# Gated cross-attention and mixture of experts: first pair's second batch in 32-bit products, masks once per bank, warm-up products first

## The edit

For the second batch of the first pair (`whole(0, r)` for rings 4 to 7), the weighted scores stay in 32 bits and are multiplied with 32-bit values in one product instead of three; the 32-bit values lie in the tile that later holds the low half of `B1`. Those rings have no `c_high` and no `low_part`, and that batch no `value_low`. The mask is written into an argument bank only for the first ring that uses it in a pair; later rings add the difference of heads (`steps`, four small operations more in the constants) to what the bank holds. Ten calls of two warm-up products stand in front of the first transposes, and others are moved. The lists of all engines are put in a new order, that of the weight splits among them (the lists below go to the middle of the first pair's scores; behind it they are changed in the same way). Cut to its core:

```diff
+    WHOLE = (1,)
...
-        head_of = sb("head_of", [H3, 2, HB], BF16)
+        head_of = sb("head_of", [H3, 4, HB], BF16)
...
-        c_lo = either("c_lo", [(m, r) for m in range(NP) for r in range(8)])
+        c_lo = either("c_lo", [(m, r) for m in range(NP) for r in range(8) if m > 0 or r // 4 not in WHOLE])
...
-        NINIT = 15
+        NINIT = 15 + len(WHOLE)
+        BIASED = ()
...
+        wide_values = [b1w[b][:, 0:2 * NH * (DH + 1)].bitcast(F32).rearrange("p (h e) -> p h e", h=NH) for b in range(2)]
...
+        def whole(m, r):
+
+            return m == 0 and r // 4 in WHOLE
...
+        SPLIT = [(m, r) for m in range(NP) for r in range(8) if not whole(m, r)]
...
+                for b in WHOLE:
+                    pool.memset(wide_values[b][:, :, DH:DH + 1], 1.0).then_inc(c_pool.sem, 1)
+                pool.wait_ge(c_pool.sem, 9 + len(WHOLE))
                 pool.affine_select(out=ident[:, :], in_=ident[:, :], compare_op=ALU.not_equal, fill=1.0, base=0,
...
             constants()
+            centring()
             rstd(0, 0, 0)
             rstd(0, 0, 1)
-            centring()
             scaled_sums(0, 0)
...
                 act.wait_ge(c_d.sem, c_d.at(m, r + 1))
-                if r >= 4:
-                    act.wait_ge(av_p.sem, av_p.at(m, r // 2 - 1))
-                elif m > 0:
-                    act.wait_ge(av_p.sem, av_p.at(m - 1, r // 2 + 3))
+                earlier_users = [(a, k) for a, k in SPLIT if (a, k) < (m, r) and k % 4 == r % 4]
+                if earlier_users:
+                    a, k = earlier_users[-1]
+                    act.wait_ge(av_p.sem, av_p.at(a, k // 2 + 1))
...
-                act.activation(vaug[0][:, b, :, 0:DH], heads(H[b][:, :]), ACT.Copy).then_inc(vc_h.sem, 1)
+                dst = wide_values[b] if n == 0 and b in WHOLE else vaug[0][:, b]
+                act.activation(dst[:, :, 0:DH], heads(H[b][:, :]), ACT.Copy).then_inc(vc_h.sem, 1)
...
             gate_loads()
+            key_high(0)
             query_high(0, 0)
-            key_high(0)
             query_high(0, 1)
-            value_high(0, 0)
+            weights("down0a")
             tanh_gates()
             table("natural_log_exp_and_others")
             softplus(0)
+            rstd(1, 0, 0)
+            value_high(0, 0)
+            turned(0)
             value_high(0, 1)
-            turned(0)
-            weights("down0a")
-            rstd(1, 0, 0)
             rstd(1, 0, 1)
+            query(1, 0)
             weights("up0a")
-            em_exp(0)
-            query(1, 0)
+            weights("a1")
             decay_exp(0, 0)
             decay_exp(0, 1)
+            em_exp(0)
             c_high(0, 0)
             decay_exp(0, 2)
+            decay_exp(0, 3)
             c_high(0, 1)
-            decay_exp(0, 3)
             c_high(0, 2)
             decay_exp(0, 4)
             decay_exp(0, 5)
             c_high(0, 3)
             evacuate(0, 0)
+            decay_exp(0, 6)
             query(1, 1)
-            c_high(0, 4)
-            c_high(0, 5)
-            decay_exp(0, 6)
             evacuate(0, 1)
             decay_exp(0, 7)
             query_high(1, 0)
+            squares(0, 0)
+            weights("up0b")
             evacuate(0, 2)
-            c_high(0, 6)
-            c_high(0, 7)
             key_high(1)
-            squares(0, 0)
+            query_rest(1, 0)
...
                     prior = divmod(8 * m + r - 4, 8)
-                    dve.wait_ge(c_hi.sem, c_hi.at(prior[0], prior[1] + 1))
-                    dve.wait_ge(*c_lo.done(*prior))
+                    if whole(*prior):
+                        dve.wait_ge(av_p.sem, av_p.at(prior[0], prior[1] // 2 + 1))
+                    else:
+                        dve.wait_ge(*high_scores(*prior))
+                        dve.wait_ge(*c_lo.done(*prior))
...
+                steps = head_of[:, :, :].rearrange("k i (b c q) -> k i b c q", b=2, q=4)
+                for i in range(2):
+
+                    a, z = steps[:, i], steps[:, 1 - i]
+                    dve.wait_ge(c_dve.sem, 5)
+                    tt(steps[:, 2 + i, :, :, 2:4], a[:, :, :, 2:4], z[:, :, :, 0:2], ALU.add).then_inc(c_dve.sem, 1)
+                    tt(steps[:, 2 + i, 1, :, 0:2], a[:, 1, :, 0:2], z[:, 0, :, 2:4], ALU.add).then_inc(c_dve.sem, 1)
...
             constants()
+            centring()
             first_stats(0, 0)
+            gate_weights(0)
             moments(0, 0, 0)
             first_stats(0, 1)
             moments(0, 0, 1)
+            gate_weights(1)
             query(0)
+            gate_weights(2)
             query(1)
+            key_low(0)
             query_low(0, 0)
-            key_low(0)
             query_low(0, 1)
-            gate_weights(0)
-            centring()
-            gate_weights(1)
-            gate_weights(2)
-            value_low(0, 0)
+            first_stats(1, 0)
+            moments(1, 0, 0)
             gates(0)
             gate_size(0)
-            first_stats(1, 0)
+            first_stats(1, 1)
             log_forget(0)
-            moments(1, 0, 0)
-            first_stats(1, 1)
+            moments(1, 0, 1)
             running(0)
-            value_low(0, 1)
+            value_low(0, 0)
+            offset(1, 0, 0)
             maxima(0)
             part(0, 0)
-            moments(1, 0, 1)
             remainder(0, 0)
             part(0, 1)
+            offset(1, 0, 1)
             remainder(0, 1)
-            offset(1, 0, 0)
+            em_arg(0)
             part(0, 2)
-            em_arg(0)
             weights("up0a")
...
-                mm(four, identb[:, :], future[:, :].unsqueeze(1).to_broadcast([P, 4, P]), True)
-                own = head_of[:, :, :].rearrange("k i (b c q) -> k i b q c", b=2, q=4)[:, :, r // 4, r % 4, :]
-                mm(four, part3[:, 0, :], own[:, 0, :].unsqueeze(2).to_broadcast([H3, 4, P]), False)
+                if r < 2:
+                    mm(four, identb[:, :], future[:, :].unsqueeze(1).to_broadcast([P, 4, P]), True)
+                first = 0 if r < 2 else 2
+                own = head_of[:, first:first + 2, :].rearrange("k i (b c q) -> k i b q c", b=2, q=4)[:, :, r // 4, r % 4, :]
+                if n not in BIASED:
+                    mm(four, part3[:, 0, :], own[:, 0, :].unsqueeze(2).to_broadcast([H3, 4, P]), False)
...
             def products(m, g):
+                b = g // 2
                 if g == 0:
                     pe.wait_ge(em_d.sem, em_d.at(m, 1))
-                    pe.wait_ge(vc_l.sem, vc_l.at(m, 2))
                 else:
                     pe.wait_ge(av_s.sem, av_s.at(m, g))
+                if g % 2 == 0 and whole(m, 2 * g):
+                    pe.wait_ge(vc_h.sem, vc_h.at(m, b + 1))
+                elif g % 2 == 0:
+                    pe.wait_ge(*low_values(m, b))
+                if whole(m, 2 * g):
+                    for r in (2 * g, 2 * g + 1):
+                        pe.wait_ge(c_d.sem, c_d.at(m, r + 1))
+                        for c in range(4):
+                            o = ((r % 2) * 4 + c) * (DH + 1)
+                            last = mm(G[:, o:o + DH + 1], Ct[:, r % 4, c, :], wide_values[b][:, 4 * c + r % 4, :],
+                                      start=(r == 2 * g and c == 0), stop=True)
+                    last.then_inc(av_p.sem, 1)
+                    return
                 for a, w in ((0, 0), (0, 1), (1, 0)):
                     for r in (2 * g, 2 * g + 1):
                         if w == 0 and a == 0:
-                            pe.wait_ge(c_hi.sem, c_hi.at(m, r + 1))
+                            pe.wait_ge(*high_scores(m, r))
                         if a == 1:
                             pe.wait_ge(*c_lo.done(m, r))
                         for c in range(4):
@@ -1763,7 +1813,7 @@
 
             def begin():
...
             def begin():
                 pe.wait_ge(c_pool.sem, NINIT)
-                pe.wait_ge(c_dve.sem, 6)
+                pe.wait_ge(c_dve.sem, 10)
...
             begin()
+            warm(2)
+            warm(2)
+            warm(2)
+            warm(2)
+            warm(2)
+            warm(2)
+            warm(2)
+            warm(2)
+            warm(2)
+            warm(2)
             query_T(0, 0)
             query_T(0, 1)
-            warm(8)
-            centred(0)
+            warm(2)
+            warm(2)
             gates(0, True)
             gates(0, False)
-            warm(4)
+            centred(0)
+            warm(2)
+            log_sums(0)
+            turn(0)
+            warm(2)
+            em_T(0)
             scores(0, 0)
-            log_sums(0)
-            warm(3)
-            turn(0)
-            warm(2)
-            warm(6)
             scores(0, 2)
-            em_T(0)
+            warm(2)
             exponents(0, 0)
             exponents(0, 1)
+            warm(2)
             exponents(0, 2)
             exponents(0, 3)
-            scores(0, 4)
+            warm(2)
             exponents(0, 4)
```

(194 more changed lines are left out.)

409 lines of the change are left out of this document (185 added, 224 removed).

## The computation

```python
# first layer, per head (q = layernorm(x), k = v = ctx)
ig, fg = [q, k, v] @ Wi + bi, [q, k, v] @ Wf + bf
log_D = where(lower triangle, cum(log_sigmoid(fg)) differences, -inf) + ig
D = exp(log_D - max(log_D))
C = (q @ k.T) / sqrt(32) * D
Cn = C / (maximum(abs(C.sum(-1)), exp(-max_log_D)) + 1e-6)
h = Cn @ v;  hn = (h - mean) * rsqrt(var + 1e-6) * ln_scale
x = x + tanh(g_xattn) * hn
# second layer (x' = layernorm(x)), N tokens, F = 2048, D = 512, 8 experts of rank 8
probs = softmax(x' @ W_r.T + b_r); top 2
for k in (0, 1):
    h = gelu(x' @ W1.T + b1 + z1_k @ B1 * 2)      # z1_k = rows of the chosen expert
    y = h @ W2.T + b2 + z2_k @ B2 * 2
    res += w_k * y
x = x + tanh(g_ffn) * res
```

## Baseline

| | |
|---|---|
| time, median of 3 executions | 178.79 us (178.7 to 203.13) |
| span of the profiled execution, slowest core | 177.6 us |
| spans of the 8 cores | 174.8 to 177.6 us |
| TensorE busy | 158.1 us (89%) |
| VectorE busy | 134.1 us (76%) |
| ScalarE busy | 109.0 us (61%) |
| GpSimd busy | 26.1 us (15%) |
| chain that ended last, by engine | TensorE 75%, VectorE 9%, ScalarE 7%, DMA 4% |

### Profiler output for the unedited kernel

How to read it: one execution, slowest core, us unless ns; L and a number is a source line. 1 busy time by engine, 2 the same in 40 slices (tenths; PEclk the granted TensorE clock), 3 DMA queues, 4 the chain that set the end, 5 groups by cost and what they waited for, 6 DMA issues and landing times.

```text
span 177.6 us, 4294 instructions; the slowest of 8 cores (174.8 to 177.6 us)
## 1 busy us (share of the span) xinstructions
PE 158.1 (89%) x1723; PEld 110.0 (62%) x1723; DVE 134.1 (76%) x294; ACT 109.0 (61%) x217; POOL 26.1 (15%) x40
## 2 busy tenths in 40 slices
PE   0069989958799999999999999999999999999981
PEld 0046457746476887867857757867777667575540
DVE  1257999999999999999999988973665442644843
ACT  2034699999999899757694668425543452446400
POOL 5060000230000000030656320480000000000000
PEclk9999999988999999999999999999999999999999
DMA  3999999039200500000600500000030000000003
GB/s 68 266 299 340 172 315 328 23 20 353 104 4 20 220 2 4 0 4 0 240 0 17 221 4 0 6 0 0 0 122 0 0 4 0 0 4 0 0 0 118
DMA packets 4610, 14.54 MB, mean 82 GB/s; under 512 B 752, under 2 KB 880, under 8 KB 4464
## 3 DMA queue, kind: packets, MB, share of 16 engines
q1 hardware_dynamic: 4448, 14.06, 24.6%
q10 hardware_dynamic: 144, 0.23, 0.9%
HBM read 13.24 MB, written 1.05 MB: 80 GB/s over the span
## 4 chain that ended last, share of the span: by engine, by line
PE 75%; DVE 9%; ACT 7%; DMA 4%; issue 2%; DVEq 1%; POOL 0%; ACTq 0%
PE hid L1504 32%; PE y L1504 27%; PE u_lora L1504 8%; DMA xin<-in_x 4%; PE ring L1504 3%; PE gates_av L1504 2%; ACT C_h L550 2%; ACT decay L541 2%; DVE kT_l L1163 1%; PE ring L1647 1%; DVE x L919 1%; DVE x L923 1%; DVE bn L929 1%; PE ring L1638 1%; DVE st L900 1%
## 5 line engine op out<-in xcount | busy, mean ns | idle before, releaser
L1504 PE MATMUL y<-w_h,gvs 128*128 128x512 f16 x128 | 42.9, 379 | 0.0
L476 ACT ACTIVATE hid<-hid,b1s 128x256 f32<-128x256 f32 x64 | 26.7, 470 | 19.6 <-PE hid L1504 14.1
L1504 PE MATMUL hid<-xT_h,w_h 128*128 128x256 f16 x128 | 34.9, 273 | 0.0
L1504 PE MATMUL hid<-xT_h,w_l 128*128 128x256 f16 x128 | 34.9, 273 | 0.0
L1504 PE MATMUL hid<-xT_l,w_h 128*128 128x256 f16 x128 | 34.9, 272 | 0.0
L1504 PE MATMUL u_lora<-a,gvs 128*128 128x128 f16 (+1 forms) x256 | 31.7, 206 | 0.0
L1504 PEld LDWEIGHTS u_lora<-a,gvs 128*128 128x128 f16 x256 | 18.8, 98 | 10.6 <-issue 2.3
L1504 PE MATMUL y<-w_l,gvs 128*128 128x512 f16 x64 | 24.3, 379 | 0.0
L499 ACT ACTIVATE gvs<-hid 128x512 f16<-128x512 f32 x16 | 10.1, 631 | 15.1 <-DVE hid L843 8.0
L1504 PEld LDWEIGHTS y<-w_h,gvs 128*128 128x128 f16 x128 | 12.5, 98 | 10.2
L843 DVE TENSOR_TENSOR hid<-hid,rb 128x512 f32<-128x512 f32 x16 | 11.0, 686 | 10.3 <-ACT hid L476 10.3
(11 more groups left out here) (224 smaller groups left out, 352.6 us busy)
## 6 DMA issues: line engine op xcount, KB each, us to landing
stage<-in_w2t SPq DMA_DIRECT2D x4, 512.0 KB, 3.7
kvin<-in_ctx_T SPq DMA_DIRECT2D x2, 512.0 KB, 7.1
hid<-in_w1t SPq DMA_DIRECT2D x2, 512.0 KB, 12.3
gvs<-in_w1t SPq DMA_DIRECT2D x2, 512.0 KB, 8.6
stage<-in_b1lo SPq DMA_DIRECT2D x1, 1024.0 KB, 13.9
kvin<-in_w1t SPq DMA_DIRECT2D x2, 512.0 KB, 5.7
kvin<-in_w2t SPq DMA_DIRECT2D x2, 512.0 KB, 3.6
xoo<-in_small SPq DMA_DIRECT2D x1, 912.0 KB, 14.2
```

What stands on the lines that cost most here:

```text
L476: act.activation(hid[:, int(second), i % 2, k * T:(k + 1) * T], H[i % 2][:, k * T:(k + 1) * T], ACT.Gelu_apprx_tanh, bias=b1s[:, 2 * i + k ...
L1504: return pe.matmul(out_, l, r, start=start, stop=stop, skip_group_check=True)
```

## Forecast, written ahead of the run

TensorE bounds from about 50 to 172 us, the ScalarE-VectorE chain before. Gains 2.4 + 1.0 - 0.3 + 1.3 + 1.0 = 5.4 us, less 1.5 us taken back, gave 174.9 us, range 171.8 to 178.8 us.

## Timing with the edit

Faster: a run takes 1.2% less time than it did.

The changed kernel takes 176.34 us (median of 4 executions, 175.81 to 176.69) against 178.8 us of the kernel before: 0.9875 of it, with a 95% interval of 0.985 to 0.9901, or 1.25% faster. The execution of before at 203.13 us, far above the other three, was a disturbed one and is in no ratio. The profiled execution spans 174.8 us on its slowest core, core 5, and 172.3 to 174.4 us on the others.

What follows compares the result with a forecast made beforehand.

Steps and rivals of the forecast that it cites:

- the largest term: First pair's score stage: 2.4 us for casts and remainders plus 1.0 us of waiting, less 0.3 us for 32-bit products.
- casts and remainders saved: Stage from 24 to 36 us: four casts leave ScalarE, four remainders VectorE; alternating with exponentials, counted once, 2.4 us.
- shorter way to the last products: Score stage: the last products no longer wait for cast and remainder, another 1.0 us gained.
- less 0.3 us for the 32-bit products: Score stage: longer 32-bit products run mostly where TensorE has room, so only 0.3 us is taken off.
- The prediction's own bound for them: 16 32-bit products per bank pair replace 48 short ones; at 0.16 us each or less, up to 2.6 us.
- The prediction's own way to the other side: Warm-up products delay first transposes, or moved weight splits come late for first-pair products: 180 us; slower by over 2%, chance 0.07.
- Masks in the full stretch: Second pair's arguments, TensorE full: six masks left out, starting 0.22 us apart, save 1.3 us.
- TensorE is never idle: From about 50 us to 172 us, only what reaches TensorE earlier or leaves it moves the end.
- The first pair's masks, counted as nothing: First pair's arguments: the sum has no term for masks left out there, only for the second pair's six.
- Front, 1.0 us: Before the scores: gate weights split early, keys before queries and TensorE already warm start the gates 1 us earlier.
- TensorE already warm: Front: one of the reasons given for the gates starting 1 us earlier.
- Taken back, 1.5 us: VectorE and ScalarE, almost full until 70 us, must still split the weights moved behind: 1.5 us off the gain.

## Afterwards

### Why the prediction was half right

The prediction gave 174.9 us, 3.9 us faster, with 171.8 to 178.8 us as the range. The kernel took 176.34 us, 2.4 us faster: inside the range, the direction right, and the gain over-rated, so that it came out within 2% and not over it. That the time fell so near is in part luck: the largest term was 3.6 us too high, and a deduction made for another reason and two gains that were not forecast made up for most of it.

The main cause of what was measured: the gain belongs to the new order of the lists together with the two new pieces of work, not to the pieces alone. Masks written once and 32-bit products in the old lists took 179.94 us, 1.2 us more than the kernel before; with the new lists and their warm-up products they take 176.34 us. Stage by stage on each core, and compared with those two pieces in the old lists, the new lists took 0.8 us out of the score stage, where five warm-up products (1.08 us) no longer stand ahead of the last products; 1.1 us out of the normalisation behind it; and 0.9 us out of the full stretch of TensorE, where two waits for ScalarE (0.57 us) are gone. The gates started 0.6 us earlier. The pieces are needed in turn: in the new lists, masks for every ring took 180.69 us, and split halves 181.8 us at the places that I gave the calls. The new lists without either piece were not run. On the median core the last product starts 3.2 us earlier; the slowest core, which is what counts, lost part of that to a stretch at the lower clock.

- **Score stage: casts and remainders saved (2.4 us), shorter way to the last products (1.0 us), less 0.3 us for the 32-bit products.** This step failed. It took the two engines that alternate as the ones that would still set the pace, and priced the longer products as work beside them. From the first exponential to the last evacuation the stage got 0.5 us longer on every core at full clock (12.1 to 12.6 us), since two groups of sixteen 32-bit products, 1.90 and 1.83 us where 48 short ones would take 1.20 us each, now stand one behind the other on the chain, with transposes between them. The prediction's own bound for them, 2.6 us, was that of one group, and there are two. With 32-bit products alone in the old order the stage took 13.8 us, and the kernel got 2.7 us slower. The casts and remainders do weigh where they are put back into the new lists: the stage then took 15.1 us instead of 12.6 on a core whose clock was up for nearly all of it. But that is 2.5 us against other lists, and at places of my choice; against the kernel before there was nothing to win, because TensorE took over as the engine that sets the pace. The prediction's own way to the other side, warm-up products and late weight splits, did not name it either.
- **Masks in the full stretch, 1.3 us.** The size was right, and shown: with the masks put back in the second pair alone the kernel took 177.97 us, 1.6 us more, and on one core the full stretch grew by 1.31 us. But it was right only with the new lists. The masks alone in the old order gave 178.54 us, no measurable gain: the full stretch got 0.3 us shorter, and TensorE began to wait for ScalarE, 0.57 us in two places. "TensorE is never idle" holds for the kernel as it is; it does not say that the engine behind it could go any faster.
- **The first pair's masks, counted as nothing.** Too low: with masks for every ring put back in the new lists, the score stage took 13.4 us instead of 12.6 on the six cores at full clock, 0.8 us for them. TensorE, with the 32-bit products on it, sets the pace there too: on such a core its chain of waits is all TensorE from 21.0 to 34.6 us. In the old lists with split halves the same masks were worth under 0.1 us in this stage (12.0 against 12.1 us).
- **Front, 1.0 us.** Right in size: the gates started 1.0 us earlier by the medians. Of the reasons given, "TensorE already warm" was not what helped: the twenty products held the transposes up from 8.8 to 10.9 us, and the transposes, at 1.0 instead of 2.0 us, gave back half of that. Without those products the gates came another 1 us earlier, the first exponential 0.4 us, and the two cores at full clock ended no earlier (last product at 168.7 and 169.1 us, against 168.3 to 169.9 us). What the products are worth stays open, since without them the four executions took 178.21 to 182.91 us. What is left are the other two reasons, gate weights and keys split earlier, and a change that the prediction names only in passing: in the list of TensorE the gates now stand ahead of the centring products, which took 0.9 us just in front of them before (13.8 to 14.7 us on core 0), and they wait for VectorE's query remainder alone. None of these was run apart.
- **Taken back, 1.5 us, for full engines and late weight splits.** Nothing of the kind shows: from the router's first product to the last product TensorE stood idle for 0.48 us on core 0, as in the kernel before. The reordered normalisation behind the scores was even 0.9 us shorter, and so was the way from the gates to the first exponential, by 0.3 us, gains that were not forecast. What took time back was the clock: core 5 was at 1.2 GHz from 32.6 to 39.5 us. Its score stage took 13.5 us and the stretch behind that 13.1 us, where the cores at full clock took 12.6 and 12.2 us, so the clock cost it about 1.8 us, and it is the core that set the span (174.8 us; the slowest of the cores at full clock spans 173.8 us).

On the clock the Trainium skill's page "TensorE: Matmul & The Clock Gate", section "Part 1: The HAM clock gate", says: "the default state is throttled, and activity releases the throttle." The kernel with split halves put back in the new order agrees: on core 1 TensorE was busy for 1.83 of 4 us from 34 to 38 us, and the granted clock was 0.77 in that stretch and 0.50 in the next 4 us. Core 5 of the changed kernel does not, in its rows: TensorE was busy for 4.00 of 4 us from 26 to 30 us and again from 30 to 34 us, as on core 6, and of these two the clock fell on core 5 alone (0.83 from 30 to 34 us, where core 6 has this row):

```profile
30.00:34.00 4.00, 4.00 (x36) 3.68 (x36) 4.00 (x10) 3.81 (x8) 1.19 (x1) 1.00 0.48 193
```

So busy time as the profile models it did not tell which core would lose its clock.

### What to carry to other kernels

Work taken from two engines that alternate is worth its time only until the third engine is full: price the replacement by its own duration on the chain, one group behind the other, before counting what it saves. A list order tuned for one set of durations has its fillers and waits in it; a change of the pieces without a new order can lose what it should win, so the pieces and the order are to be tried together and apart. The metric is the slowest core: look at the clock of all cores in each stretch, since one core in eight that loses its clock in a stage costs time that the median core never sees.

### What the runs showed of the hardware

- A 32-bit product of 128x128 with 33 columns took 0.12 us, start to start, against 0.025 us for a 16-bit one, and sixteen of them 3.62 us on a core at the lower clock against 1.90 us at the higher: the dearer form on TensorE also makes a fall of the clock dearer.
- Whether the clock falls differs between cores that run the same list with nearly the same times. In the changed kernel two of eight cores went back to the lower clock before 46 us, core 4 from 20.4 to 23.8 us and core 5 from 32.6 to 39.5 us. In the kernel before it was seven of eight, for 3.4 us each between 36.8 and 42.4 us; core 4, which kept its clock, was no faster from its last evacuation to the router's first product (11.8 us, as on all the others). The lower clock cost nothing while VectorE set the pace (the chain of waits of core 0 lies on it from 32.9 to 42.2 us), and about 1.8 us on core 5, where TensorE did.
- Twenty 512-column products at the start of the kernel took 6.5 us: on core 5 the first ones start 0.43 us apart and those from 8.8 us on 0.22 us apart, as in the full stretch. In this kernel TensorE starts at half its later rate, although the clock column shows 1.00 in these first stretches too: there the column does not tell, and the spacing of the products is to be read instead.
